# Gather slots, resident node tables and the order of the segment sums in an edge-message stage

### What is the reference?

```python
h = jnp.maximum(_layernorm(x, axis=-1), 0.0)
gate = jax.nn.sigmoid(jax.nn.silu(rbf @ W1 + b1) @ W2 + b2)
msg = gate * h[src]
aggr = jax.ops.segment_sum(msg, dst, num_segments=h.shape[0])
```

### What does the change do?

The message stage gets four slots for gathered rows in place of two, and the gathers are unrolled and take their indices straight from `src_of`, with no copy to `src_idx`. x and h stay in SBUF from the preparation, which normalises in five chunks; the ids are gathered during the preparation from the inputs, and the weights are loaded and the bias split there as well. On TensorE the four windows of a turn are summed together ahead of the first layer, and the second layer is one piece. VectorE's loop is unrolled by four; its adds keep their order, and the PSUM banks stay three. What follows is the message stage and the core of the rest.

```diff
+DEEP = 4
-        hg = sb("hg", [128, 2, NW, D], FP32)
+        hg = sb("hg", [128, DEEP, NW, D], FP32)
...
         @block.gpsimd
         def _(pool):
...
-            def step(back):
-                g = back(0)
-                if g is None:
-                    return
-                need(pool, msg_ready, g.n - 1)
-                pool.wait_ge(ids_ready, g.n + 1)
-                pool.wait_ge(passed, g.n + 1)
-
-                pool.tensor_tensor(t.gate_cell[:, 1:2], t.gate_cell[:, 0:1], t.gate_cell[:, 0:1], ALU.add).then_inc(passed, 1)
-                for j in range(NW):
+            for n in range(TURNS):
+                if n >= DEEP:
+                    pool.wait_ge(msg_ready, n - DEEP + 1)
+                for j in range(n * NW, (n + 1) * NW):
                     pool.indirect_dma_start(
-                        out=hg[:, g.slot, j, :], out_offset=None, in_=h_dram[:, :],
-                        in_offset=bass.IndirectOffsetOnAxis(ap=src_i[:, g.slot, j:j + 1].bitcast(U32), axis=0)
-                    ).then_inc(hg_in[g.slot], 16)
-
-            pipeline(pool, TURNS, DEPTH, step)
+                        out=hg[:, n % DEEP, j % NW, :], out_offset=None, in_=h_dram[:, :],
+                        in_offset=bass.IndirectOffsetOnAxis(ap=t.src_of[:, j:j + 1].bitcast(U32), axis=0)
+                    ).then_inc(hg_in[n % DEEP], 16)
 
         @block.tensor
...
                 if g4 is not None:
                     pe.wait_ge(high_ready, g4.n + 1)
                     pe.wait_ge(low_ready, g4.n + 1)
-                    add_up(g4, (0, 1))
+                    add_up(g4, (0, 1, 2, 3))
...
-                    down(g, (0, 1))
-                if g4 is not None:
-                    add_up(g4, (2, 3))
-                if g is not None:
-                    down(g, (2, 3)).then_inc(gate_done, 1)
+                    down(g, range(NW)).then_inc(gate_done, 1)
...
         @block.scalar
...
-                    if isinstance(g.n, int) and g.n in (2, 3):
-
-                        to, of = ((t.x1, x), (t.h, h_dram))[g.n - 2]
-                        move(act, to[:, :, :], of.rearrange("(n p) d -> p n d", p=P), xh_in)
...
         @block.vector
...
-                g = back(0)
-                if g is not None:
-                    need(dve, hg_in[g.slot], g.half * (16 * NW))
-                    v.tensor_copy(src_i[:, g.slot, :], src_of[:, bass.ds(g.n * NW, NW)]).then_inc(ids_ready, 1)
                 if g4 is not None:
                     add(g4, (0, 1), buckets)
...
-                    dve.wait_ge(hg_in[g.slot], (g.half + 1) * (16 * NW))
+                    dve.wait_ge(hg_in[g.deep], (g.round + 1) * (16 * NW))
...
-            pipeline(dve, TURNS, DEPTH, step)
+            pipeline(dve, TURNS, DEPTH, step, DEEP)
```

In the preparation:

```diff
-        xs = sb("xs", [P, NT, D], FP32)
-        hs = sb("hs", [P, NT, D], FP32)
+        xs, hs = t.x1, t.h
...
+            pool.memset(t.sums[:, :, :], 0.0)
+            pool.wait_ge(rows_at, 1)
+            gather_ids(pool, t, raw, (src, dst), raw_in)
...
+            normalize(3)
+            normalize(4)
...
+            place_ids(dve, v, t, raw, raw_f, ps_ids, raw_in, raw_floats, raw_turned)
+            dve.wait_ge(w_in, 7 * 16)
+            split_row(nc, link, t, b2s, b2r, b2w)
```

More of the change, by code:

```diff
@@ L72, in __call__, with gather_ids, turn_ids, place_ids @@
         self.eng.wait_ge(self.sem, self.n)
-def prepare(nc, t, x, src, dst, h_dram, ids_dram):
+def gather_ids(pool, t, raw, ids, raw_in):
+    for k, a in enumerate(ids):
+        for c in range(IDC):
+            pool.indirect_dma_start(out=raw[:, k, c, :], out_offset=None, in_=a.rearrange("(n o) -> n o", o=1),
+                                    in_offset=bass.IndirectOffsetOnAxis(ap=t.row_at[0:IDW, c:c + 1].bitcast(U32), axis=0)
+                                    ).then_inc(raw_in[k], 16)
+def turn_ids(nc, pe, t, raw_f, ps_ids, raw_floats, raw_turned):
+    for k in range(2):
+        pe.wait_ge(raw_floats, k + 1)
+        for c in range(IDC):
+            last = nc.tensor.transpose(ps_ids[:, k, c * IDW:(c + 1) * IDW], raw_f[:, k, c, :], t.ident[0:IDW, 0:IDW])
+        last.then_inc(raw_turned, 1)
+def place_ids(dve, v, t, raw, raw_f, ps_ids, raw_in, raw_floats, raw_turned):
+    for k in range(2):
+        dve.wait_ge(raw_in[k], 16 * IDC)
+        v.tensor_copy(raw_f[:, k, :, :], raw[:, k, :, :]).then_inc(raw_floats, 1)
+    dve.wait_ge(raw_turned, 1)
+    v.tensor_copy(t.src_of[:, :], ps_ids[:, 0, 0:NG])
+    dve.wait_ge(raw_turned, 2)
+    v.tensor_tensor(t.local_of[:, :], ps_ids[:, 1, 0:NG], t.group_first[:, :], ALU.subtract)
+def prepare(nc, t, x, src, dst, h_dram, ids_dram, W1, b1, W2, b2):
     with ExitStack() as ctx:
@@ L101, in prepare @@
         start_f = sb("start_f", [128, IDC], FP32)
+        raw = sb("ids_raw", [IDW, 2, IDC, WIN], I32)
+        raw_f = sb("ids_float", [IDW, 2, IDC, WIN], FP32)
+        b2r = sb("b2r", [3, D], FP32)
+        b2w = sb("b2w", [3, 3, D], FP32)
+        b2s = sb("b2s", [3, D], BF16)
         ps_hot, ps = (ctx.enter_context(nc.psum_tensor(n, [128, 512], FP32)) for n in ("ps_hot", "ps_sort"))
+        ps_start = ctx.enter_context(nc.psum_tensor("ps_start", [128, 512], FP32))
         ps_row = ctx.enter_context(nc.psum_tensor("ps_row", [128, 2, 512], FP32))
-        made, chain, var_ready, std_ready, norm_ready, h_ready, h_out = (
-            sem(n) for n in ("made", "prep_chain", "var_ready", "std_ready", "norm_ready", "h_ready", "h_out"))
-        ids_copied = sem("ids_copied")
+        ps_ids = ctx.enter_context(nc.psum_tensor("ps_ids", [128, 2, 512], FP32))
+        made, chain, var_ready, std_ready, norm_ready, h_ready, h_out, cleared = (
+            sem(n) for n in ("made", "prep_chain", "var_ready", "std_ready", "norm_ready", "h_ready", "h_out", "cleared"))
+        ids_copied, w_in, starts_set, rows_at, raw_floats, raw_turned = (
+            sem(n) for n in ("ids_copied", "w_in", "starts_set", "rows_at", "raw_floats", "raw_turned"))
+        raw_in = [sem("src_raw_in"), sem("dst_raw_in")]
         ids_in, next_in, hot_made, histogram, falls_ready, groups_ready, ends_set, passed_ready, rows_set = (
@@ L110, in prepare @@
         XC = 5
-        x_in = [sem(f"x_in{c}") for c in range(NT // XC)]
+        CHUNKS = NT // XC
+        x_in = t.chunk_in
         block = ctx.enter_context(nc.Block())
@@ L118, in _ @@
             sp.dma_start(after[:, :], dst[1:N_EDGES].rearrange("(p c) -> p c", p=CHK)).then_inc(next_in, 16)
-            for k, a in enumerate((src, dst)):
-                sp.dma_start(ids_dram[k:k + 1, :], a.rearrange("(o n) -> o n", o=1)).then_inc(ids_copied, 16)
             x_v = x.rearrange("(n p) d -> p n d", p=P)
-            for c in range(NT // XC):
+            for c in range(CHUNKS):
                 move(sp, xs[:, c * XC:(c + 1) * XC, :], x_v[:, c * XC:(c + 1) * XC, :], x_in[c])
             h_v = h_dram.rearrange("(n p) d -> p n d", p=P)
-            for c in range(NT // XC):
+            for c in range(CHUNKS):
                 sp.wait_ge(h_ready, c + 1)
                 move(sp, h_v[:, c * XC:(c + 1) * XC, :], hs[:, c * XC:(c + 1) * XC, :], h_out)
-            sp.wait_ge(h_out, LAND * (NT // XC))
-            sp.wait_ge(ids_copied, 32)
+            sp.wait_ge(h_out, LAND * CHUNKS)
         @block.gpsimd
@@ L182, in _ @@
[L182 to L187, removed]
+            for odd in range(2):
+                act.dma_start(t.w1[odd * R:(odd + 1) * R, :], W1).then_inc(w_in, 16)
+            act.dma_start(t.w2[:, :, :], W2.rearrange("(m p) n -> p m n", p=128)).then_inc(w_in, 16)
@@ new lines, in _ @@
+            act.dma_start(t.b1c[:, :], b1.rearrange("(m p) -> p m", p=128), allow_slow_non_contiguous=True).then_inc(w_in, 16)
+            for r in range(3):
+                act.dma_start(b2r[r:r + 1, :], b2.rearrange("(o n) -> o n", o=1)).then_inc(w_in, 16)
+            for k, a in enumerate((src, dst)):
+                act.dma_start(ids_dram[k:k + 1, :], a.rearrange("(o n) -> o n", o=1)).then_inc(ids_copied, 16)
+            for c in range(CHUNKS):
+                at = slice(c * XC, (c + 1) * XC)
+                act.wait_ge(var_ready, c + 1)
+                nc.scalar.activation(rstd[:, at], nmr[:, at], ACT.Sqrt).then_inc(std_ready, 1)
+                act.wait_ge(norm_ready, c + 1)
+                for n in range(c * XC, (c + 1) * XC):
+                    last = nc.scalar.activation(hs[:, n, :], xs[:, n, :], ACT.Relu, bias=nmr[:, n:n + 1],
+                                                scale=rstd[:, n:n + 1])
+                last.then_inc(h_ready, 1)
@@ L189, in _ @@
+            act.wait_ge(ids_copied, 32)
         @block.vector
@@ L192, in _, with normalize @@
             v = nc.vector
+            def normalize(c):
+                at = slice(c * XC, (c + 1) * XC)
+                dve.wait_ge(x_in[c], LAND)
+                for n in range(c * XC, (c + 1) * XC):
+                    last = v.bn_stats(stats[:, n, :], xs[:, n, :])
+                link(last)
```

(100 more changed lines are left out.)

53 lines of the change are left out of this document (13 added, 40 removed).

### What did one profiled run look like?

One profiled execution on the slowest core, in us unless ns is written; L12 is line 12 of the kernel. 1 busy time (PEld: TensorE's weight loads), 2 busy tenths in 40 slices (PEclk: granted clock), 3 DMA queues, 4 the chain that ended last, 5 costly groups with the idle time before them and its releaser, 6 DMA issues. The chain is left out here.

```text
span 2310.4 us, 49263 instructions
## 1 busy us (share of the span) xinstructions
PE 1932.5 (84%) x13431; PEld 1470.8 (64%) x13486; DVE 1172.0 (51%) x3097; ACT 818.1 (35%) x1777; POOL 662.9 (29%) x750
## 2 busy tenths in 40 slices
PE   2678888888888884976366668999999999999977
PEld 1456666666666663754122226888888888888864
DVE  5356666666666666333799994333322232232211
ACT  2244444444444442332123333333332233333211
POOL 1446666666666663114573000000000000000000
PEclk6789999999999997987668999999999999999998
DMA  5653333333333331022121001000002100000017
GB/s 140 135 126 91 91 91 91 91 90 91 91 91 91 91 88 33 2 62 49 40 72 39 0 0 29 1 2 1 2 2 51 35 1 2 1 1 2 7 31 165
DMA packets 176748, 122.27 MB, mean 53 GB/s; under 512 B 100966, under 2 KB 162458, under 8 KB 176626
## 3 DMA queue, kind: packets, MB, share of 16 engines
q1 hardware_dynamic: 143116, 52.80, 9.8%
q0 software_dynamic: 23936, 58.31, 9.1%
q10 hardware_dynamic: 9584, 9.60, 1.8%
HBM read 99.83 MB, written 21.23 MB: 52 GB/s over the span
## 5 line engine op out<-in xcount | busy, mean ns | idle before, releaser
L1279 PE MATMUL ps_term<-term,counts 125*128 125x256 f16 x7500 | 824.8, 274 | 12.0 <-DVEq L1311 12.0
L1279 PEld LDWEIGHTS ps_term<-term,counts 125*128 125x128 f16 x7500 | 736.0, 98 | 100.8 <-issue 11.9
L535 POOL DMA_INDIRECT hg<-h_nodes,src_idx x440 | 474.6, 1079 | 154.8 <-issue 153.6
L568 PE MATMUL psG<-w,hid 128*128 128x256 f32 x1760 | 417.0, 380 | 0.0
L568 PEld LDWEIGHTS psG<-w,hid 128*128 128x128 f32 x1760 | 327.4, 191 | 52.4 <-issue 0.8
L1319 DVE SCALAR_TENSOR_TENSOR val<-ps_term,inv_deg,low_sum 125x128 f32<-125x128 f32 x300 | 105.3, 351 | 454.0 <-ACT low_sum L1291 434.5
L1084 PE MATMUL ps_count<-hot_key,hot_part 128*128 128x325 f16 x1000 | 187.7, 333 | 122.2 <-DVE hot_key L1148 121.1
L1084 PEld LDWEIGHTS ps_count<-hot_key,hot_part 128*128 128x128 f16 x1000 | 69.9, 104 | 239.9 <-DVE hot_key L1148 194.4
L675 DVE TENSOR_TENSOR sums<-sums,psA 125x257 f32 x440 | 185.4, 421 | 58.4 <-DVE sums L675 46.4
L637 ACT ACTIVATE gate<-psG 128x1024 f32<-128x1024 f32 x110 | 112.7, 1025 | 284.1 <-PE psG L568 284.1
L1291 ACT ACTIVATE low_sum<-ps_term,inv_deg 125x128 f32<-125x128 f32 x300 | 110.2, 367 | 271.3 <-PE ps_term L1279 270.8
(11 more groups left out here) (225 smaller groups left out, 1584.7 us busy)
## 6 DMA issues: line engine op xcount, KB each, us to landing
attr_tile<-in_edge_attr SPq DMA_DIRECT2D x440, 32.0 KB, 1.8
hg<-h_nodes,src_idx POOLq DMA_INDIRECT x440, 2.8
xs<-in_x SPq DMA_DIRECT2D x5, 560.0 KB
h_nodes<-hs SPq DMA_DIRECT2D x5, 560.0 KB
x<-in_x ACTq DMA_DIRECT2D x1, 2800.0 KB
h<-h_nodes ACTq DMA_DIRECT2D x1, 2800.0 KB
x_nodes<-x SPq DMA_DIRECT2D x1, 2800.0 KB
y_nodes<-y ACTq DMA_DIRECT2D x5, 560.0 KB
```

The lines of the kernel that those rows point to most:

```text
L535: pool.indirect_dma_start(out=hg[:, g.slot, j, :], out_offset=None, in_=h_dram[:, :], in_offset=bass.IndirectOffsetOnAxis(ap=src_i[:, g.sl ...
L568: last = nc.tensor.matmul(psG[:, j, :], hid[:, g.slot, j % 2, m, j // 2 * WIN:(j // 2 + 1) * WIN], w2[:, m, :], start=False, stop=(j % 2 = ...
L1279: last = nc.tensor.matmul(ps[m % SL][:, 0:2 * HALF], t.counts[0:P, n * N_NODES + k * P:n * N_NODES + k * P + 128], term[odd][:, k, :], sta ...
```

### How long did it take before?

| what | value |
|---|---|
| time, median of 3 | 2312.92 us (2311.32 to 2313.6) |
| the profiled execution, and its span | 2312.01 us, 2310.4 us |
| TensorE's granted clock, whole span, share of full speed | 0.937 |
| busy in the span: PE, DVE, ACT, POOL | 1932.5, 1172.0, 818.1, 662.9 us |
| last work of VectorE in the preparation ends | 41.78 us |
| first gather of ids (`ids_raw`) starts | 51.67 us |
| first transpose of the message stage (`psT`) starts | 66.22 us |
| `msg` starts on VectorE, late in the loop | 836.11, 843.11, 850.53, 857.55, 864.98, 871.98 us |

### What happened to the run time?

Run time went up by 24.4%.

The changed kernel takes 2878.78 us (2870.36 to 2885.4), against 2313.26 us for the kernel before on the same chip: a ratio of 1.2443, 95% interval 1.2407 to 1.248. The direction was forecast; the size was not: the loss is 565 us, against 272 forecast, and the time lies outside the range of 2525 to 2710 us.

The account below looks back on a forecast made before the run. The prediction took a message-stage loop through TensorE, ScalarE and VectorE to set the turn. 2313 us, plus 300 for the longer loop, less 25 for reloads and earlier start, gave about 2585 us, range 2525 to 2710.

Parts of the forecast that it names:

- The main cause: Message stage: summing four windows together moves the wait for VectorE's first add to the second layer's front; adds some 300 us.
- I expect its clock to hold: TensorE in the message stage: idles about 3 us each turn, yet its clock holds; only the upper bound allows some loss.
- some loss: TensorE's clock in the message stage: a possible loss, allowed for only by the range's upper bound of 2710 us.
- The size of the loop: Message stage, loop through TensorE, ScalarE and VectorE: about 10.0 us a turn against 7.2, over 108 turns some 300 us more.
- The gap on VectorE: VectorE's step in the message stage: the 2.29 us gap put down to the gather is mostly four bucket-number loads.
- About 0.5 us a turn: Message stage: the saving from four gather slots and dropping the index copy, only about 0.5 us a turn.
- About 10 us sooner: Start of the message stage: ids and weights handled ahead of it let it start about 10 us sooner, an estimate.
- The stall of 13.3 us: VectorE stood 13.3 us behind the reloads of x and h; the change takes these off the path.
- the 25 us set down for stall and start: Forecast sum: 25 us subtracted for the reloads of x and h going and the message stage starting sooner.
- The other side: Message stage: gather holds the turn, VectorE's loads then hide, TensorE runs at about 6.1 us; about 2170 us; faster 0.06.

### Why was the prediction right in direction and too small?

**The main cause, which the prediction named.** The time rose from 2313 to 2879 us because the four segment sums were put together ahead of the first layer while their PSUM banks stayed three. The fourth window uses the bank of the first and must wait until VectorE has added the first; VectorE does this only behind the message of the turn before, which needs that turn's gate. In the new order everything from the first layer to the end of the second stands behind this wait, in one loop over three engines. With TensorE's order alone put back, the changed kernel took 2262 us; with that order alone put into the kernel before, 2926 us. With the order kept and two windows put into one bank (the edge counts left out), so that no window waits for an add of its own turn, it took 2228 us; with the three banks kept and only the fourth window moved behind the second layer, 2246 us. So the cause is the wait for the shared bank at its new place; the sums being together or the second layer in one piece is not.

**The step that failed: "I expect its clock to hold".** The prediction saw that TensorE would idle about 3 us a turn, and wrote that its clock would hold. TensorE idled 3.7 to 4.0 us, and its granted clock fell from 1.00 to a mean of 0.77 in the stage. The first layer's 8 matmuls took 2.08 us in place of 1.13, the second layer 3.6 to 5.1 us in place of 3.6 to 3.8. With 20 matmuls that serve nothing put into the wait, the clock was 0.99 and the kernel took 2623 us. The loss of 566 us is thus 255 us of lower clock and a net 310 us: the longer loop less what the rest of the change gains. The sum held only the second part; the range allowed for "some loss" of clock, 125 us above the forecast, and the clock cost twice that. The Trainium skill says, in "TensorE: Matmul & The Clock Gate", Part 1, that the lower level is the default state and that activity releases it. This case's traces agree: work that serves nothing, put into the wait, kept the engine at its upper level and saved 255 us.

**The size of the loop was right.** The sum of rows gave 10.0 us a turn at full clock; with the clock held up by the filled wait, the turn measured 10.33 us, and that kernel lies 310 us above the kernel before, where the forecast was 272 us. The 0.33 us a turn between them make 36 us over 110 turns, nearly the whole difference.

**The gap on VectorE was read rightly.** The prediction took the gap before the adds, put down to a gather by the profile, for the loads of four bucket numbers (1.7 us in its sum). In the changed kernel the gap is 1.8 us; when one load of four registers takes their place, with the fourth window last, the add follows the message with no gap at all. The price per turn was right; that one load hides wholly behind the message was not expected.

**The gains were over-estimated where they were guessed.** "About 0.5 us a turn" for the four slots and the index copy: with the old order the turn fell from 7.21 to 6.94 us, so 0.27 us, and with two slots, VectorE's loop kept at four steps, the kernel still took 2262.5 us. The slots are worth nothing. The loop of four steps, to which the prediction gave no term, is worth 20 us, or 0.20 us of the 0.27: with two steps, as in the kernel before, the turn is 7.14 us. That leaves at most 0.07 us a turn for the index copy and the rest; the copy alone was not tried. "About 10 us sooner": the first transposes came 0.64 us sooner and the first message 1.4 us later. Two rows show what was slower: VectorE's first cast stood for 5.57 us beside GpSimd's clearing of the sums, where it had taken 0.38 us, and the attributes were fetched later, from 60.42 us on in place of 56.87 us. How much each cost is open; with the clearing moved and the cast back at 0.38 us the time was the same. The stall of 13.3 us behind the reloads of x and h did go. Without TensorE's new order the change gains 51 us in all: about 30 us are 110 turns of 0.27 us, and some 20 us lie in the first eight turns, where the stall was (the ninth message comes at 135.71 us in place of 156.07). That the 25 us set down for stall and start came near this is in part luck, since the start gave nothing.

**The other side.** The strongest way to a faster time was that the gather held the turn, and that TensorE would run at its own 6.1 us once it was gone. The gather did not hold it: with TensorE's old order, two slots took 2262.5 us and four took 2262.1. But a turn does take 6.16 us, and the kernel 2168 us, when the old order is kept and VectorE's four loads (and those of the attributes' rows) become one: so the loads held it, not the gather. The two loads were not tried apart in the old order; with the fourth window last, the load of the rows left the turn as it was.

**The best version.** All of the change but TensorE's order, with these single loads, took 2168.5 us, 0.938 of the kernel before.

### What carries over to other kernels?

When a consumer of a bank is also downstream of the producer, draw the loop through all engines and ask what the new order puts inside it: moving the same work to the other side of one wait made a turn of 7.2 us into one of 10.3, even with the clock held up. Then price the clock as a term of its own wherever TensorE is left idle in every turn: here it cost 255 us, beside a net 310 us for the loop. And look at what the sequencer does between two instructions, since four register loads in a row left a gap of 1.8 us in each turn, and one load of four left none.

### What did the runs show of the hardware?

**The clock and the length of a wait.** Three kernels had a wait of TensorE in each turn, by its matmul rows 3.7 to 4.0 us with a granted clock of 0.77 (the changed kernel), 2.03 us with 0.85 (its four bucket loads made one, turn 9.70 us), and 1.8 to 2.0 us with 0.99 (20 added matmuls ahead of it, turn 10.33 us). Waits of nearly the same length, about 2 us, went with 0.85 and with 0.99. What decides between them was not settled.

**GpSimd and VectorE.** A clearing of 5.45 us on GpSimd held a cast of VectorE for 5.57 us that takes 0.38 us alone. Moved to another place, it held another operation there for 5.00 us (0.39 us in the changed kernel), and cut into 25 pieces it held the cast for 6.16 us. An operation with one of its two inputs in PSUM, begun while the clearing ran, took its usual 0.61 us. The Trainium skill, "GPSIMD Engine Reference", 1. Specifications, says that the two engines share their SBUF interfaces, with contention where VectorE's instruction uses a 2-port mode or has two SBUF inputs. The traces agree that the two engines get in each other's way; the two held operations had one SBUF input each, and whether they ran in a 2-port mode no run shows. In these rows the held operation stood until the whole clearing had ended.
